# The transfer of the turned row maxima issued by ScalarE instead of GpSimd

**Profiler page.** One profiled execution on the slowest core, in us unless ns is written; L12 is line 12 of the kernel. 1 busy time (PEld: TensorE's weight loads), 2 busy tenths in 40 slices (PEclk: granted clock), 3 DMA queues, 4 the chain that ended last, 5 costly groups with the idle time before them and its releaser, 6 DMA issues. The chain is left out here.

```text
span 1030.9 us, 15510 instructions
## 1 busy us (share of the span) xinstructions
PE 874.6 (85%) x5615; PEld 374.9 (36%) x5632; DVE 621.8 (60%) x1157; ACT 519.6 (50%) x1093; POOL 227.5 (22%) x286
## 2 busy tenths in 40 slices
PE   3799999897589999999979037999999999999744
PEld 1466656543234444444435001223232333332322
DVE  4456655434623333333777067898898988995086
ACT  2434443345422222223344004888887888888655
POOL 3021222200134444444455110010001100010010
PEclk9899999999789999999999556999999999999968
DMA  9000000000222111100002311001101011000001
GB/s 330 1 1 1 2 1 1 1 1 0 77 72 64 41 37 35 41 31 11 1 1 69 125 76 53 32 26 55 54 28 76 25 56 50 31 2 3 1 1 41
DMA packets 16744, 40.02 MB, mean 39 GB/s; under 512 B 1904, under 2 KB 9456, under 8 KB 14624
## 3 DMA queue, kind: packets, MB, share of 16 engines
q1 hardware_dynamic: 16016, 37.05, 10.1%
q10 hardware_dynamic: 144, 1.81, 0.5%
q0 software_dynamic: 512, 0.21, 0.1%
HBM read 34.59 MB, written 4.26 MB: 38 GB/s over the span
## 5 line engine op out<-in xcount | busy, mean ns | idle before, releaser
L1643 DVE TENSOR_REDUCE sa_NM<-ps 128x1 f32<-128x1024 f32 x256 | 300.9, 1217 | 75.5 <-PE ps L1526 73.3
L1606 ACT ACTIVATE sa_PR<-ps 128x512 f32<-128x512 f32 x512 | 270.3, 599 | 54.1 <-PE ps L1544 52.2
L1544 PE MATMUL ps<-sa_QS,sa_KS 75*32 75x512 bf16 x2048 | 159.4, 387 | 12.6 <-DMA sa_QS<-sa_MT 10.2
L1102 POOL TENSOR_TENSOR ex_cw<-ex_sg,ex_CB 128x512 f32<-128x512 f32 x88 | 111.3, 1266 | 142.4 <-ACT ex_sg L1069 102.8
L1069 ACT ACTIVATE ex_sg<-ps 128x512 f32<-128x512 f32 x88 | 52.4, 597 | 172.2 <-PE ps L1001 160.1
L1525 PE MATMUL ps<-sa_KS,sa_QS 64*128 64x512 bf16 x256 | 94.5, 409 | 50.0 <-PEq L1268 36.7
L1555 PE MATMUL ps<-sa_PR,sa_VG 128*32 128x512 f32 x1024 | 134.2, 600 | 0.3 <-ACT sa_PR L1606 0.2
L1151 DVE TENSOR_TENSOR ex_h<-ex_cw,ps 128x512 f32<-128x512 f32 x88 | 60.4, 687 | 103.5 <-POOL ex_cw L1102 102.6
L1007 PE MATMUL ps<-ex_h,WB 128*128 128x512 f32 x176 | 91.5, 601 | 6.9 <-ACT ex_yT L1057 3.8
L1526 PE MATMUL ps<-sa_KH,sa_QH 64*128 64x512 bf16 x256 | 94.5, 409 | 0.0
L1000 PE MATMUL ps<-XNT,WB 128*128 128x512 f32 (+1 forms) x176 | 91.6, 603 | 2.3 <-ACT ex_sg L1069 2.3
(11 more groups left out here) (251 smaller groups left out, 1148.8 us busy)
## 6 DMA issues: line engine op xcount, KB each, us to landing
ex_CB<-comb SPq DMA_DIRECT2D x32, 256.0 KB, 3.2
sa_QS<-parts_q SPq DMA_DIRECT2D x24, 192.0 KB
sa_KS<-parts_k SPq DMA_DIRECT2D x24, 192.0 KB
WB<-pack_b SPq DMA_DIRECT2D x1, 4360.0 KB, 16.2
sa_QH<-parts_q SPq DMA_DIRECT2D x16, 192.0 KB
WC<-pack_c SPq DMA_DIRECT2D x1, 1924.5 KB, 7.7
WA<-pack_a ACTq DMA_DIRECT2D x1, 1766.0 KB, 7.4
parts_q<-sp_SPL SPq DMA_DIRECT2D x12, 128.0 KB, 2.4
```

What stands on the lines that cost most here:

```text
L1102: pool.tensor_tensor(cw[:, ch % 2, :], sg[:, ch % 2, :], CB[:, e, :], ALU.mult).then_inc(cw_ready, 1)
L1544: ins = pe.matmul(ps[32 * c:32 * (c + 1), bank(n), :], KS[0:KR, g % NQ, kc // 4, h, k:k + 32], QS[0:KR, g % NQ, u % 2, h, :], start=True, ...
L1606: act.activation(PR[:, kc % 2, h, :], ps[:, bank(n), :], ACT.Exp, scale=SCALE).then_inc(ring_used, 1)
L1643: dve.tensor_reduce(NM[:, v % 2, x:x + 1], ps[:, 2 * (t % 2):2 * (t % 2) + 2, :].rearrange("p b n -> p (b n)"), AX.X, ALU.max, negate=True ...
```

**Starting point.**

| | us |
|---|---|
| median of 3 runs | 1036.49 |
| lowest, highest | 1035.47, 1038.31 |
| the profiled execution, its own time | 1032.76 |
| the profiled execution, its span | 1030.9 |
| TensorE busy in the span | 874.6 (85%) |
| VectorE busy | 621.8 (60%) |
| ScalarE busy | 519.6 (50%) |
| GpSimd busy | 227.5 (22%) |
| stretch 625 to 970 of the span: TensorE / VectorE / ScalarE / GpSimd busy | 328.83 / 279.57 / 283.22 / 31.05 |

**Task.**

```python
query, key = qt_c + qt_r, kt_c + kt_r            # [2, 16, 1024, 8]
attn = jnp.einsum('bhqd,bhkd->bhqk', query, key) / scale
attn = jax.nn.softmax(attn, axis=-1)
out = jnp.einsum('bhqk,bhkd->bhqd', attn, value)
```

**Modification.** GpSimd no longer issues the transfer of `MT` into `QS`. ScalarE issues it right after its copy into `MT`, once that copy has been written. The tiles, the transfer and its semaphore are the same.

```diff
-                def maxima_in(v):
-
-                    pool.wait_ge(ring_used, place["maxima", v] + 1)
-                    pool.dma_start(QS[MR:KR, (v // 2) % NQ, v % 2, :, :].rearrange("i h n -> i (h n)"),
-                                   MT[:, v % 2, :]).then_inc(rows_in[v % 2], 16)
-
...
                 for v in range(NU):
                     split_maxima(v)
-                    maxima_in(v)
                     if v >= 2:
                         divide(v - 2)
...
                     act.activation(MT[:, v % 2, :], ps[0:3 * NS, bank(n), 0:P], ACT.Copy).then_inc(ring_used, 1)
+                    act.wait_ge(ring_used, n + 1)
+                    act.dma_start(QS[MR:KR, (v // 2) % NQ, v % 2, :, :].rearrange("i h n -> i (h n)"),
+                                  MT[:, v % 2, :]).then_inc(rows_in[v % 2], 16)
```

**Outcome.** The kernel now needs 3.7% more time.

The kernel with the change takes 1073.15 us in the median, against 1035.98 us before (four runs of each): ratio 1.0369, 95% interval 1.0329 to 1.0408. The profiled execution took 1072.75 us with a span of 1071.0 us, 40.1 us more than before.

The account below looks back on a forecast made before the run. The prediction took TensorE's waits for the maxima in the second attention as the bound, at most about 10 us to win. Its sum was 1036.5 - 5.6 + 1.8 = 1032.7 us; it predicted 1032.5 us, between 1025 and 1042.

Parts of the forecast that it names:

- seven of 16 units wait for the transfer: Second attention, before each unit's first key pass: TensorE waits for the maxima in 7 of 16 units, 10.2 us in all.
- ScalarE starts the issue about 0.2 us sooner: After the copy into `MT`: ScalarE can start the issue perhaps 0.2 us sooner than GpSimd, which took from 776.13 to 776.42.
- the landing: Transfer of `MT` into `QS`: the hardware queue shortens it by 0.6 us; with the sooner issue, 5.6 us won in seven units.
- The charge for ScalarE: Issue on ScalarE, some 0.68 us, starts its next exponential about 0.3 us late: 0.2 us in nine units, 1.8 us.
- The rival that the prediction named: Six late units: ScalarE's issue held behind SyncE's, 1.5 us or more; 9 us more, 1045 us; slower by over 0.3%: chance 0.20.
- The landing isn't sooner: Part of the 1045 us rival, in the six late units: with ScalarE's issue held, the maxima's transfer lands no sooner.

**Why the prediction was wrong.**

The main cause of the 37 us is not on ScalarE. The transfer of the maxima moved to a hardware queue, where its 12 KB went as 48 packets of 256 B on three DMA engines, the same three on which SyncE's loads queued 8 KB packets. Where loads run, each of the small packets waited for one large one, some 0.3 us at a time and 16 times on each engine, while GpSimd's software queue had sent the same 12 KB as three packets of 4 KB. With the same loads merely started a few steps later, so that only the first unit's maxima still meet loads, the changed kernel took 1026.69 us instead of 1073.15, and the kernel with GpSimd issuing took 1024.41, where the kernel before took 1032.06 in the same rounds. Between the two issuers 2.3 us are left of 37.

Point by point:

- The prediction took it that seven of 16 units wait for the transfer, 10.2 us in all, and that long landings stand beside SyncE's loads. That was right. The seven are the first unit and six late ones in the steady part behind it, and the same seven wait afterwards.
- That ScalarE starts the issue about 0.2 us sooner was right: 0.03 us behind the copy, where GpSimd took 0.29.
- The failed step was the landing: the prediction let the hardware queue shorten it by 0.6 us ("I take 0.6 us as an estimate"), and so booked 5.6 us of gain over seven units. It got longer. In a late unit the time from issue to use rose from 5.5 us to 10.0. TensorE's wait rose by 28.5 us, from 10.2 to 38.7. The estimate came from the spread of landings on the old queue and said nothing of how the new queue would cut the transfer, or which engines it would use. The Trainium skill (DMA: Bandwidth & Descriptors, "Issuing engine by pattern") calls the queues of SyncE and ScalarE generally faster than GpSimd's; in the crowded units here the traces show the opposite, 10.0 us against 5.5.
- Two runs separate the count of turns from other explanations. With the loads' packets halved to 4 KB, issue to use fell from 10.0 to 7.4 us and the kernel to 1063.06 us. With the maxima sent as three transfers, spread over 16 engines so that a crowded engine has six turns instead of 17, it fell to 6.6 us and the kernel took 1049.83 us, though ScalarE then issued three times.
- The charge for ScalarE, 0.2 us in each of the nine units without a wait, was too high. It holds the issue for 0.73 us and its next exponential starts 0.33 us later, as forecast (0.68 and 0.3), but from one issue of the maxima to the next it is 20.74 us with either issuer where there is no wait. Three issues, 1.84 us, are no longer taken up: 1.1 us on average for each such period.
- A term was missing: TensorE's clock. Around the restart behind the five longest waits of the steady part (5.0 to 6.2 us), its granted clock averaged 0.53 to 0.66 of the higher level over 8 us, against 1.00 in an undisturbed unit, and the first key tile took 0.62 us instead of 0.40. Before the change the clock fell behind one wait only (0.79 over 8 us). In all the seven units lost 40.3 us, of which 28.5 are waiting; the rest, 12 us, lies behind the restarts, and it was larger where the lower level lasted longer.
- The rival that the prediction named, slower at 1045 us, had ScalarE held behind SyncE's issues for 1.5 us or more. It was not: its issues in the six late units of the steady part lasted 0.73 to 0.77 us, and 1.38 once, at the first unit. "The landing isn't sooner" was the right half of it, and far too mild. So neither the forecast nor its rival had the mechanism.

Open is why the first packet of the maxima on a loaded engine comes some 3 us late. It did not shrink with the size of the loads' packets. It is on the loaded engines alone: with the maxima spread over 16 engines, 13 of them began 1.2 us after the issue and the other three at 3.9 us. GpSimd's transfer met it as well: its last packet came 4.4 to 4.7 us after the issue in the six late units, against 1.6 to 2.2 us in the nine without a wait. So little of the difference between the issuers is left to it; 16 turns of 0.3 us alone are about the 4.5 us between 5.5 and 10.0. Not shown is how much GpSimd's queue also owes to which engines it used: in four of its six late units the three 4 KB packets were through 1.5 to 2.7 us after the issue, in the other two after 4.2 to 4.3.

**What to carry to other kernels.**

Before a small transfer is moved to another queue, look at what else is in flight at that moment and on which DMA engines, and count packets on the fullest engine: a transfer with three rows on one side has few engines and many turns. Moving the bulk loads off the moment of the small, urgent transfer was worth more than the choice of issuer had promised: 8 us with GpSimd (1032.06 to 1024.41), some 45 us with ScalarE (1073.15 to 1026.69, in different rounds). A short issue on a busy engine can be free; read that from the time between two issues where nothing waits, in both traces.

**What the runs showed that was not expected.**

- The same 12 KB went as three packets of 4 KB (and 29 tiny ones) from the software queue, and as 48 of 256 B (and three tiny ones) from ScalarE's hardware queue.
- A delay ahead of the first packet on a loaded engine, 3 us here, stayed the same with 4 KB and 8 KB packets and grew to over 9 us where the loads went slower on eight engines. By an estimate from the loads' packets it is the time in which each loaded engine moved some 65 to 76 KB.
- Loads of eight rows on eight DMA engines moved 62 GB/s, less than loads of 24 rows on three engines, about 80 GB/s, though each issue cost SyncE 0.30 us instead of 0.68 (34 issues for a group instead of 12). The kernel with these loads took 1124.6 us with ScalarE issuing the maxima and 1092.14 us with GpSimd. Why eight engines were slower was not tried.
